# One expert's LoRA product folded into the feed-forward weights, a full-height mask product, and a new stage order

## What was changed

The A B product of the first chosen expert is computed once, from float32 A rows in which the rows of the other experts are zero, as four products of 128x128 by 128x512. Each is added by VectorE to one staged piece of `wi` before ScalarE splits the piece. `base1` loses its `lb0` matmul; the wait for `u` moves to `delta1`. `pick` has two matrices instead of three. `lora_b` has a buffer of its own, so `mask1` is loaded early. The mask product takes 128 rows of float32r (125 of them zero) by a row of 154 read twice, instead of three rows of bfloat16. GpSimd clears one buffer more at the start. `ORDER` is another list with the same kinds of stages and four `fold` stages.

```diff
 # pool
-            nc.gpsimd.memset(ones3[:, :], 1.0).then_inc(memset_ok, 1)
+            nc.gpsimd.memset(ones[:, :].bitcast(F32), 1.0).then_inc(memset_ok, 1)
+            nc.gpsimd.memset(mask_row[:, :, :].bitcast(F32), 0.0).then_inc(memset_ok, 1)
 # sync: loads
+            sp.dma_start(mask1[0:CTX, :], t_in["mask1"]).then_inc(in_mask1, 16)
             for n in PIECE_ORDER[5:8]:
                 load_piece(n)
             ...
-            load_piece(PIECE_ORDER[8])
-            sp.wait_ge(lora_lo, 5)
-            sp.dma_start(mask1[0:CTX, :], t_in["mask1"]).then_inc(in_mask1, 16)
-            for n in PIECE_ORDER[9:]:
+            for n in PIECE_ORDER[8:]:
                 load_piece(n)
 # scalar: piece
+                    if n in FOLDED:
+                        act.wait_ge(folded.sem, folded.at(*FOLDED[n]))
+                    else:
+                        act.wait_ge(in_piece[slot_of_piece[n]], 16 * (piece_before(n)[1] + 1))
 # vector: picks
+                    v.tensor_scalar(is_first[:, :], late[:, C_EXPERT:C_EXPERT + 1], topk16[:, 0:1], None, ALU.is_equal).then_inc(pick_step, 1)
 ...
+                    dve.wait_ge(in_lora_a, 16)
+                    v.tensor_scalar(first_a, lora_a, is_first[:, 0:1], None, ALU.mult).then_inc(first_ok, 1)
+                elif kind == "fold":
+                    a, = key
+                    n = 8 + a
+                    slot_rows = piece_slots[slot_of_piece[n]]
+                    dve.wait_ge(in_piece[slot_of_piece[n]], 16 * (piece_before(n)[1] + 1))
+                    dve.wait_ge(side_full.sem, side_full.at("fold", a))
+                    v.tensor_tensor(slot_rows, side_of("fold", a)[:, :], slot_rows, ALU.add).then_inc(folded.sem, 1)
 # tensor
                 elif kind == "lora_b":
-                    n, = key
                     pe.wait_ge(in_lora_b, 16)
                     for h in range(2):
-                        mm(claim("lb", n, h)[0:LORA, :], pick[:, 1 + n, :], lora_b[:, h * 512:(h + 1) * 512], start=True, stop=True).then_inc(side_full.sem, 1)
+                        mm(claim("lb", h)[0:LORA, :], pick[:, 1, :], lora_b[:, h * 512:(h + 1) * 512], start=True, stop=True).then_inc(side_full.sem, 1)
+                elif kind == "fold":
+                    a, = key
+                    pe.wait_ge(in_lora_b, 16)
+                    pe.wait_ge(first_ok, 1)
+                    mm(claim("fold", a)[:, :], first_a[:, a // 2 * P:(a // 2 + 1) * P], lora_b[:, a % 2 * 512:(a % 2 + 1) * 512],
+                       start=True, stop=True).then_inc(side_full.sem, 1)
 # tensor: lg
-                    mm(bank[:, 0:LOGITS], ones3[:, :], mask_row[:, row_of(g), :], stop=True).then_inc(side_full.sem, 1)
+                    mm(bank[:, 0:LOGITS].rearrange("p (n j) -> p n j", n=2), ones[:, :],
+                       mask_row[:, row_of(g), :].unsqueeze(1).broadcast_to([P, 2, PAIR]), stop=True).then_inc(side_full.sem, 1)
 # tensor: u
-                    pe.wait_ge(lora_lo, 5)
+                    pe.wait_ge(lora_lo, 1)
 # tensor: up0 and base1
-                                        start=k == 0, stop=not l and k == DCH - 1)
-                    if l:
-                        if c == 0:
-                            pe.wait_ge(u_lo.sem, u_lo.at(g))
-                        last = mm(bank[:, :], lb0[:, cols], u3[0:LORA, g % 2, :], stop=True)
+                                        start=k == 0, stop=k == DCH - 1)
                     last.then_inc(up_full.sem, 1)
                 elif kind == "delta1":
                     g, c = key
+                    if c == 0:
+                        pe.wait_ge(u_lo.sem, u_lo.at(g))
+                        pe.wait_ge(lora_lo, 3)
                     pe.wait_ge(act_ok.sem, act_ok.at(1, g, c))
 # ORDER, the stretch where the weights of the second feed-forward are prepared (all 80 lines are rewritten like this)
-up0.2.3 stats.2.1.0 down.0.2.0 soft.3.1 exp.3.3 soft.3.2 pT.3.0 qp.0 pT.3.1 bias.2.1 high0.2.2 high0.2.3 down.0.2.1 pv.3.0 sc.0 res0.3.0
-sc_low.0
-up0.2.4 down.0.2.2 soft.3.3 stats.1.3.0 pT.3.2 piece.9 out.0.0 high0.2.4 pT.3.3 res1.0.0 out.0.1 stats.3.0.0 pv.3.1 res1.0.1
+up0.2.3 pT.3.0 vp_low.0 qp.0 soft.3.2 down.0.2.0 high0.2.2 high0.2.3 piece.8 down.0.2.1 pT.3.1 sc.0 pv.3.0 res0.3.0 soft.3.3
+up0.2.4 sc_low.0 fold.1 down.0.2.2 high0.2.4 stats.1.3.0 pT.3.2 out.0.0 out.0.1 res1.0.0 piece.9 pT.3.3 stats.3.0.0 pv.3.1 res1.0.1
```

More of the change, by code:

```diff
@@ L41 @@
 C_ID, C_RMS, C_B1, C_GATE, C_BQ, C_BK, C_V, C_FILL, C_END = 0, 128, 130, 138, 142, 144, 146, 148, 150
-C_LANE, C_BV, C_LATE = 0, LORA, LORA + D
-POOL_MEMSETS = 6
+C_LANE, C_BV, C_EXPERT, C_LATE = 0, LORA, LORA + D, LORA + D + 1
+POOL_MEMSETS = 7
 def row_of(g):
@@ L68 @@
 ORDER = """
[L69 to L72, removed]
+stats.0.0.0 norm.0.0.0 stats.0.0.1 wkv0 wq0 lnT.0.0.0 q.0.0 norm.0.0.1 ctx_stats piece.1 lnT.0.0.1 kv.0 rope.0.0 q.0.1 rope.0.1 qT.0.0 kvT.0
@@ L73 @@
+stats.0.1.0 qT.0.1 gates lg.0.0 piece.4 lg.0.1 exp.0.0 norm.0.1.0 exp.0.1 lg.0.2 lg.0.3 soft.0.0 exp.0.2 soft.0.1 stats.0.1.1 vo.0 pT.0.0
+lnT.0.1.0 piece.0 pT.0.1 pv.0.0 soft.0.2 exp.0.3 norm.0.1.1 soft.0.3 res0.0.0 pT.0.2 lnT.0.1.1 pT.0.3 pv.0.1 stats.1.0.0 q.1.0 res0.0.1
+norm.1.0.0 stats.1.0.1 lnT.1.0.0 norm.1.0.1 piece.2 q.1.1 rope.1.0 lnT.1.0.1 rope.1.1
 up0.0.0 qT.1.0 high0.0.0
-up0.0.1 qT.1.1 piece.5 lg.1.0 lg.1.1 stats.0.2.1 lg.1.2 exp.1.0 down.0.0.0 soft.1.0 exp.1.1 exp.1.2 soft.1.1 lg.1.3 stats.0.2.0 exp.1.3
@@ L99 @@
[L99 to L122, removed]
-base1.1.4 down.1.1.0 sc.3
[L124 to L138, removed]
+up0.0.1 qT.1.1 lg.1.0 piece.3 stats.0.2.1 lg.1.1 down.0.0.0 piece.5 exp.1.0 lg.1.2 exp.1.1 soft.1.0 exp.1.2 lg.1.3 stats.0.2.0 soft.1.1
@@ new lines @@
+soft.1.2 high0.0.1 exp.1.3 kv.1
+up0.0.2 pT.1.0 high0.0.2
+up0.0.3 pT.1.1 piece.7 piece.6 soft.1.3 norm.0.2.0 norm.0.2.1
+up0.0.4 pv.1.0 res0.1.0 stats.1.1.0 pT.1.2 kvT.1 down.0.0.1 pT.1.3 lnT.0.2.0 pv.1.1 stats.0.3.1 bias.0.0 lnT.0.2.1 q.2.0 res0.1.1 high0.0.3
+q.2.1
+up0.0.5 rope.2.0 down.0.0.2 high0.0.4 high0.0.5 rope.2.1 down.0.0.3 stats.1.1.1 qT.2.0 norm.1.1.0 vo.1 down.0.0.4 lnT.1.1.0 qT.2.1
+norm.1.1.1 picks high0.0.6
+up0.0.6
+up0.0.7 high0.0.7 kp.0 lnT.1.1.1 lg.2.0 down.0.0.5 exp.2.0 lg.2.1
@@ new lines @@
+up0.1.0 bias.0.1 exp.2.1 high0.1.0 bias.1.0 piece.16
+up0.1.1 down.0.0.6 lg.2.2
+up0.1.2 soft.2.0 stats.0.3.0 down.0.0.7 resf.0.0 lg.2.3 exp.2.2 pT.2.0 soft.2.1 exp.2.3 soft.2.2 norm.0.3.0 lora_a stats.2.0.1 down.0.1.0
+high0.1.1
+up0.1.3 pT.2.1
+up0.1.4 vp.0 norm.0.3.1 soft.2.3 pv.2.0 res0.2.0 pT.2.2 high0.1.2 lnT.0.3.0 down.0.1.1 pT.2.3 lnT.0.3.1 pv.2.1 q.3.0 stats.1.2.0 stats.2.0.0
+high0.1.3 norm.2.0.1 norm.1.2.0 down.0.1.2
+up0.1.5 high0.1.4 res0.2.1 down.0.1.3 rope.3.0 high0.1.5 stats.1.2.1 q.3.1 lnT.1.2.0 down.0.1.4 rope.3.1 norm.1.2.1
@@ new lines @@
+up0.1.6 qT.3.0 lora_b lnT.1.2.1
+up0.1.7 norm.2.0.0 lg.3.0 bias.2.0 high0.1.6 exp.3.0 high0.1.7 qT.3.1
+up0.2.0 bias.1.1 down.0.1.5 high0.2.0 soft.3.0 lnT.2.0.0 lg.3.1 lg.3.2 exp.3.1 bias.2.1 lnT.2.0.1 down.0.1.6 resf.0.1 high0.2.1 down.0.1.7
+up0.2.1 lg.3.3 fold.0 stats.2.1.0 exp.3.2 exp.3.3
+up0.2.2 soft.3.1
+up0.2.3 pT.3.0 vp_low.0 qp.0 soft.3.2 down.0.2.0 high0.2.2 high0.2.3 piece.8 down.0.2.1 pT.3.1 sc.0 pv.3.0 res0.3.0 soft.3.3
+up0.2.4 sc_low.0 fold.1 down.0.2.2 high0.2.4 stats.1.3.0 pT.3.2 out.0.0 out.0.1 res1.0.0 piece.9 pT.3.3 stats.3.0.0 pv.3.1 res1.0.1
@@ new lines @@
+up0.2.5 norm.1.3.0 res0.3.1
+up0.2.6 norm.3.0.0 stats.1.3.1
+up0.2.7 norm.2.1.0 fold.3 high0.2.5 stats.3.0.1 lnT.3.0.0 lnT.1.3.0 down.0.2.3 norm.3.0.1 stats.2.1.1 fold.2 piece.10 high0.2.6 norm.1.3.1
+lnT.3.0.1 down.0.2.4 piece.11 lnT.2.1.0 down.0.2.5 lnT.1.3.1 norm.2.1.1 high0.2.7 u.0
+up0.3.0 high0.3.0 resf.0.2 down.0.2.6
+up0.3.1 down.0.2.7 high0.3.1 lnT.2.1.1 piece.13
+up0.3.2 down.0.3.0 piece.14 qp.1
+up0.3.3 down.0.3.1 high0.3.2 stats.2.2.0 sc.1
+up0.3.4 down.0.3.2 bias.3.0 sc_low.1 out.1.1 out.1.0 norm.2.2.0 high0.3.3 high0.3.4 res1.1.1 res1.1.0 high0.3.5
@@ new lines @@
+up0.3.5 stats.3.1.0 down.0.3.3 stats.3.1.1 norm.3.1.0 piece.15
+up0.3.6 stats.2.2.1 high0.3.6 kp.1 down.0.3.4 norm.3.1.1 lnT.3.1.0
+up0.3.7 down.0.3.5 piece.12 norm.2.2.1 down.0.3.6 lnT.3.1.1 bias.3.1 high0.3.7
+base1.0.0
+base1.0.1 delta1.0.0 lnT.2.2.0 resf.0.3 down.0.3.7
+base1.0.2 u.1 lnT.2.2.1 down.1.0.0 delta1.0.1 qp.2
+base1.0.3 delta1.0.2 vp.1 sc.2 delta1.0.3 down.1.0.1
+base1.0.4 vp_low.1 sc_low.2 stats.2.3.0 out.2.1 out.2.0 res1.2.0 stats.3.2.0 res1.2.1
+base1.0.5 norm.3.2.0 delta1.0.4 delta1.0.5 down.1.0.2
@@ new lines @@
+base1.0.6
+base1.0.7 stats.3.2.1 lnT.3.2.0 norm.3.2.1 down.1.0.3 down.1.0.4 delta1.0.6 stats.2.3.1 delta1.0.7
+base1.1.0 lnT.3.2.1
+base1.1.1 down.1.0.5 norm.2.3.1 down.1.0.6 norm.2.3.0 delta1.1.0
+base1.1.2 lnT.2.3.0 lnT.2.3.1 delta1.1.1
+base1.1.3 delta1.1.2 resf.1.0 u.2 down.1.0.7 qp.3 delta1.1.3
+base1.1.4 down.1.1.0 sc.3
+base1.1.5 sc_low.3 delta1.1.4 down.1.1.1 out.3.0
+base1.1.6 out.3.1 down.1.1.2 res1.3.0 stats.3.3.0 res1.3.1 norm.3.3.0 delta1.1.5 down.1.1.3 delta1.1.6
+base1.1.7
```

(82 more changed lines are left out.)

1 line of the change is left out of this document (removed).

## What the kernel has to compute

```python
def _L1_ffn_ref(hidden_states, wi_w, wo_w, lora_As, lora_Bs, top_k_indices, top_k_values):
    def _expert_ffn(h, wi_w, wo_w, A, Bm):
        inter = einsum('bsd,fd->bsf', h, wi_w)
        lora = einsum('bsr,fr->bsf', einsum('bsd,rd->bsr', h, A), Bm)
        return einsum('bsf,df->bsd', relu(inter + lora), wo_w)
    out = zeros_like(hidden_states)
    for k in range(top_k_values.shape[0]):          # two experts of eight, rank 16
        A  = take(lora_As, top_k_indices[k], axis=0)
        Bm = take(lora_Bs, top_k_indices[k], axis=0)
        out = out + top_k_values[k] * _expert_ffn(hidden_states, wi_w, wo_w, A, Bm)
    return out

# x: 2 x 1024 tokens of 256; context: 2 x 77 rows of 256; 1024 hidden features
x = x + tanh(g_xattn[0]) * _L0_xattn_ref(_layernorm(x), ctx, mask, ...)   # 4 heads, RoPE, masked softmax
x = x + tanh(g_ffn[0])   * _L0_ffn_ref(_layernorm(x), w1, b1, w2, b2)     # gelu
x = x + tanh(g_xattn[1]) * _L1_xattn_ref(_layernorm(x), ctx, ctx, mask1, ...)  # relu instead of softmax
x = x + tanh(g_ffn[1])   * _L1_ffn_ref(_layernorm(x), ...)
```

## Where the time went without the edit

| | before |
|---|---|
| median of three runs | 342.53 us (341.81 to 343.34) |
| the profiled execution, its own time | 340.94 us |
| its span from first to last instruction | 339.1 us |
| TensorE (PE) busy | 320.3 us, 94% of the span, 2034 matmuls |
| TensorE weight loads (PEld) | 278.6 us, 82% |
| VectorE (DVE) busy | 234.9 us, 69% |
| ScalarE (ACT) busy | 180.8 us, 53% |
| GpSimd (POOL) busy | 167.2 us, 49% |
| mean granted TensorE clock | 0.985 |

### Profiler output for the unedited kernel

One profiled execution on the slowest core, in us unless ns is written; L12 is line 12 of the kernel. 1 busy time (PEld: TensorE's weight loads), 2 busy tenths in 40 slices (PEclk: granted clock), 3 DMA queues, 4 the chain that ended last, 5 costly groups with the idle time before them and its releaser, 6 DMA issues.

```text
span 339.1 us, 5685 instructions
## 1 busy us (share of the span) xinstructions
PE 320.3 (94%) x2034; PEld 278.6 (82%) x2034; DVE 234.9 (69%) x525; ACT 180.8 (53%) x413; POOL 167.2 (49%) x163
## 2 busy tenths in 40 slices
PE   7689879899999999999999999999999989999994
PEld 6567767799879988889888898888978968889894
DVE  3785765996746786657965588599977595456773
ACT  3457569534996347875665455544456334334240
POOL 2623665763943475466573794325533233344352
PEclk9967999999999999999999999999999999999999
DMA  7930101100000002000121100000001000100101
GB/s 249 372 109 1 31 2 62 49 13 19 3 0 2 2 0 101 1 2 4 59 64 31 33 1 2 0 0 0 2 1 64 1 2 0 62 2 0 64 0 62
DMA packets 8920, 12.46 MB, mean 37 GB/s; under 512 B 855, under 2 KB 5668, under 8 KB 8894
## 3 DMA queue, kind: packets, MB, share of 16 engines
q1 hardware_dynamic: 8424, 11.64, 10.4%
...
## 4 chain that ended last, share of the span: by engine, by line
PE 68%; DVE 15%; ACT 8%; issue 5%; DMA 1%; POOL 1%; DVEq 1%; POOLq 0%; SPq 0%; ACTq 0%
PE side L914 23%; PE up L914 20%; PE ffn_acc L914 20%; PE side L950 3%; DVE hid L895 3%; DVE hid L893 3%; ACT probs L599 2%; DVE T_l L769 2%; DMA wide<-in_wq 1%; ACT T_h L587 1%; DVE var L755 1%; DVE st L745 1%; ACT hid L674 1%; DVE pT_l L846 1%; ACT L599 1%
## 5 line engine op out<-in xcount | busy, mean ns | idle before, releaser
L533 POOL TENSOR_TENSOR hid_l<-hid,hid_h 128x512 fp32r<-128x512 f32 x64 | 84.6, 1326 | 105.0 <-ACT hid_h L689 73.2
L689 ACT ACTIVATE hid_h<-hid 128x512 fp32r<-128x512 f32 x32 | 20.2, 631 | 44.1 <-DVE hid L895 44.1
L483 POOL TENSOR_TENSOR rstd<-var,minus_half 128x2 f32<-128x2 f32 x32 | 25.0, 781 | 28.0 <-DVE var L755 14.3
L914 PE MATMUL ffn_acc<-w_h,hid_h 128*128 128x256 f32 x128 | 37.6, 294 | 0.0
L582 ACT ACTIVATE xn<-x,shift,rstd 128x256 f32<-128x256 f32 x32 | 18.9, 599 | 35.0 <-DVE shift L760 35.0
L914 PE MATMUL ffn_acc<-wo_h,hid_h 128*128 128x256 f32 x128 | 36.3, 283 | 0.9 <-POOL hid_l L533 0.9
L914 PE MATMUL ffn_acc<-w_l,hid_h 128*128 128x256 f32 x128 | 35.8, 279 | 0.0
L914 PE MATMUL ffn_acc<-wo_h,hid_l 128*128 128x256 f32 x128 | 35.8, 279 | 0.0
L914 PE MATMUL ffn_acc<-w_h,hid_l 128*128 128x256 f32 x128 | 35.8, 279 | 0.0
L914 PE MATMUL ffn_acc<-wo_l,hid_h 128*128 128x256 f32 x128 | 35.8, 279 | 0.0
L895 DVE SCALAR_TENSOR_TENSOR hid<-r,small,hid 128x512 f32<-128x512 f32 x32 | 30.9, 965 | 1.1
...
## 6 DMA issues: line engine op xcount, KB each, us to landing
...
```

What stands on the lines that cost most here:

```text
L483: nc.gpsimd.tensor_tensor(rstd[:, n, ts], var[:, n, ts], minus_half[:, ts], ALU.pow).then_inc(rstd_ok.sem, 1)
L533: nc.gpsimd.tensor_tensor(hid_l[:, s, :], hid[:, s, :], hid_h[:, s, :].bitcast(F32), ALU.subtract).then_inc(hid_lo.sem, 1)
L689: nc.scalar.activation(hid_h[:, s, :], hid[:, s, :], ACT.Copy).then_inc(hid_hi1.sem, 1)
L914: return nc.tensor.matmul(out, lhsT, rhs, start=start, stop=stop, skip_group_check=True)
```

## Forecast, written ahead of the run

TensorE was taken to bound the kernel, as long as VectorE does not become the limit. Terms of -7.4 - 4 + 2 = -9.4 us, and -0.6 us for order and clock, gave 332.5 us, range 327.5 to 337.5.

## Measured

Run time went up by 1.5%.

The changed kernel took 347.28 us (median of four runs, 344.17 to 349.25) beside 342.17 us for the kernel before (four runs, 339.89 to 343.34). The ratio is 1.0146, 95% interval 1.0103 to 1.0189: slower by about 5 us, where 10 us less were forecast (9.4 us of work and 0.6 us for the order). The profiled execution took 347.04 us, its span is 345.2 us. The changed kernel's own runs differ by how long TensorE stood at half clock: 344.17 us at a mean granted clock of 0.983, 347.04 to 349.25 us at 0.966 to 0.970. In all that follows the times are medians of all executions, while the ratios with their 95% intervals compare fast executions only (those within 1.5% of the fastest of their kernel), so a ratio can differ from the quotient of the two medians.

The account below looks back on a forecast made before the run.

Parts of the forecast that it names:

- 9.4 us of work: TensorE's work over the whole kernel: -7.4 for removed matmuls, -4 for mask products, +2 for added products.
- 0.6 us for the order: New stage order: a microsecond or two either way in the first 60 us, half-clock stretch may move; -0.6 us on balance.
- 32 matmuls are worth 7.4 us: Second feed-forward: removing the hidden values' matmuls with the first expert's LoRA saves 32 x 0.23 = 7.4 us.
- The mask products are worth 4 us: 16 mask products, about 0.44 us each, fall to about 0.14; 4.8 us estimated, perhaps 4 counts.
- 0.8 us for waits: Mask products: 4.8 us counted as perhaps 4, as half lie in the first 60 us where TensorE also waits.
- cost 2 us net: TensorE: four added float32 products of 512 columns, less two for the dropped matrix, cost about 2 us more.
- VectorE has room: VectorE gets four additions of 128x512, gives back two smaller ones, and can take them without becoming the limit.
- the 2 for the dropped matrix: TensorE: two float32 products of the dropped matrix are saved; two such took 1.95 us including the next start.
- The strongest way to the other side: Weight additions delay the second feed-forward's first chunks, second half-clock stretch comes; 10 us lost, about 344.5 us; slower: 0.02.

## Review

### Why the prediction was wrong

The forecast was 332.5 us (327.5 to 337.5), with 0.95 for faster; the changed kernel took 347.3 us against 342.2 us. **The main cause is the rewritten stage order.** With the new order alone, on the old work, the kernel took 347.9 us against 340.1 us, 7.8 us or 2.3% more. The forecast had set the order at 0.6 us in the kernel's favour. A second cause is that the 9.4 us cut from TensorE's work reached the end only in part: in the new order the new work gives back 2.8 us (a ratio of 1.0146 instead of 1.0228), and with all of it in the old order, each tile in its old accumulator bank, the kernel was 0.7% faster (339.4 us against 341.1), 2.5 us. So 7.8 us lost and 2.8 us won make the 5 us that were measured.

- *The new order adds or takes a microsecond or two, and is worth -0.6 us with the clock.* This is the step that failed: the order cost 7.8 us. Its largest part is one line. The new list scales the key and value weights ahead of the query weights and makes their common scale later, so TensorE waited 4.1 us for the low part of the query weights (1.4 us before), its first query product came 1.1 us later, and the clock was at half for 3.4 us from 11.9 us on. With that line put back, the changed kernel took 341.6 us against 340.1, a ratio of 1.0005 instead of 1.0146, almost 5 us. The 3 us that are left of the order's cost are not split by a run. In the trace they go with waits between 60 and 70 us (TensorE busy 6.95 of 10 us, 9.01 before) and a half-clock stretch of 6.8 us that follows. That the waits bring the stretch is read from their order in time; no run separates the two, and the stretch does not come in every execution. The new list also puts 57 of the 129 tiles that take accumulator banks in turn into other banks, which no run took apart from the order.
- *TensorE bounds the second feed-forward, so 32 matmuls are worth 7.4 us.* Right in kind, too large. With the 32 matmuls left out and nothing added the kernel was 1.7% or 5.9 us faster by the ratio; at the same mean clock, 0.985, it took 335.6 us against 341.4. By the medians it was 338.8 us against 341.4, as most of its executions had more time at half clock. The rest goes with longer waits: 2.0 us instead of 1.4 for a relu on ScalarE, 1.0 instead of 0.4 for split tokens ahead of a query product.
- *The mask products are worth 4 us.* The distances between starts were read well; the new product takes 0.18 us, not 0.14, so they give 16 x 0.26 = 4.2 us where 4.8 were estimated. But the wide product alone brought 0.4%, 1.3 us (339.8 us against 341.4). The forecast took off 0.8 us for waits where about 3 were due. In the trace it is waits for other engines that grew, 0.8 to 1.6 us for split exponentials at 60 us and 0.4 to 1.6 us ahead of a query product at 254 us; no run shows that they are the whole of it.
- *The four products of A and B that are added to the weights (the folds) cost 2 us net, and VectorE has room.* Their own price was sized right: leaving the four out made the kernel 1.3% or 4.4 us faster in the old order and 1.1% or 3.8 us in the new one, and 4 had been put in ahead of the 2 for the dropped matrix. Those 2 were not there to be had: with the folds left out in the old order, TensorE stood 1.6 us for the exponentials where it had made the dropped matrix. What was not seen is that tiles added and dropped shift the rotation of later tiles over the banks, up to the second feed-forward, where the count starts anew. In the old order that alone cost 1.4%, 4.8 us (ratio 1.0068 against 0.9927 with the banks of before). How much of it is in the changed kernel, whose list was written for the new number of tiles, was not run.
- *The strongest way to the other side: folds hold up the second feed-forward, and a second stretch at half clock comes.* The second half came true in the profiled execution, 20.5 us at half clock instead of 10.2, and a slower kernel was given far too small a chance, 0.02. The first half did not show: with the old first line put back, the folds cost the changed kernel 3.8 us, no more than their products. The time given for this way was also added up wrongly: 10 us lost from a saving of 9.4 end at about 343 us, not at 344.5.

In the traces the parts add up. Pricing each matmul at its usual distance between starts, TensorE's work fell by 9.8 us, what it lost at half clock rose by 4.6 us and its other waits by 11.0 us, each good to 2 or 3 us. TensorE walks one list, so a wait in a stage beside the feed-forward holds up everything behind it. The Trainium skill, "TensorE: Matmul & The Clock Gate", section "Step-by-step: what each phase is for", says that only weight loads are pulled ahead and that the matmuls themselves stay in program order. The trace agrees: at 11.87 us the first query product starts 4.11 us after the engine went idle, and no other matmul starts in between.
